# Linear attention and a mixture of experts on eight cores: the last wait of an instruction is carried by the instruction

## What was changed

In each helper of ScalarE, VectorE, GpSimd and the transfer queue the last `wait_ge` ahead of an instruction becomes `._wait_ge(...)` of the instruction itself. An instruction carries one wait; where there are more, the others stay instructions of their own. In some helpers the wait that is carried was not the last one before. Where a helper has several operations, the first carries the wait. The order of the operations stays, and so does TensorE's program. A few of the places, each for many:

```diff
             def exps(s, slot):
...
-                act.wait_ge(b_ready.sem, b_ready.at(s, slot + 1))
...
-                run(dst, src, ACT.Exp, scale=SCALE).then_inc(b_used.sem, 1)
+                run(dst, src, ACT.Exp, scale=SCALE)._wait_ge(b_ready.sem, b_ready.at(s, slot + 1)).then_inc(b_used.sem, 1)
...
             def aggregate(st, mv, st_ready, mv_ready, b):
-                dve.wait_ge(st_ready.sem, st_ready.at(b))
                 for t in range(NT):
                     last = vec.bn_aggr(mv[:, t, :], st[:, t, :])
+                    if t == 0:
+                        last._wait_ge(st_ready.sem, st_ready.at(b))
                 last.then_inc(mv_ready.sem, 1)
...
             def norm0(b):
                 j, n = b // 2, b % 2
-                dve.wait_ge(rs0_ready.sem, rs0_ready.at(b))
-                norm(lambda t: xh[b][:, t, :], lambda t: u_lin[j][:, NT * n + t, :],
-                     mv0[b], rs0[b]).then_inc(xh_ready.sem, 1)
+                first, last = norm(lambda t: xh[b][:, t, :], lambda t: u_lin[j][:, NT * n + t, :], mv0[b], rs0[b])
+                first._wait_ge(rs0_ready.sem, rs0_ready.at(b))
+                last.then_inc(xh_ready.sem, 1)
...
             def combine(b, ep):
...
-                dve.wait_ge(ex_ready.sem, ex_ready.at(b, ep + 1))
                 for i in range(2):
                     k = first + i
                     for t in range(NT):
-                        if k > 0:
+                        if k > 0 and i == 0:
                             dve.wait_ge(acc_ready[t].sem, acc_ready[t].at(b, k))
                         before = x1[b % 2][:, t, :] if k == 0 else acc[:, t, (k - 1) % 2, :]
...
+                        if i == 0 and t == 0:
+                            done._wait_ge(ex_ready.sem, ex_ready.at(b, ep + 1))
+                        elif i == 1:
+                            done._wait_ge(acc_ready[t].sem, acc_ready[t].at(b, k))
+                        done.then_inc(acc_ready[t].sem, 1)
...
             def last_z3():
 
                 dve.wait_ge(rs2_ready.sem, rs2_ready.at(LAST))
-                dve.wait_ge(n2w_ready.sem, n2w_ready.at(LAST))
                 for t in range(NT):
                     last = vec.scalar_tensor_tensor(z3[1][:, t, :], n2w[:, t, :], rs2[:, t:t + 1],
                                                     xb_ln2[LAST][:, t, :], ALU.mult, ALU.add)
+                    if t == 0:
+                        last._wait_ge(n2w_ready.sem, n2w_ready.at(LAST))
                 last.then_inc(z3_ready.sem, 1)
...
             def inverse_root(mv, ve, rs, mv_ready, ve_ready, rs_ready, b):
-                pool.wait_ge(mv_ready.sem, mv_ready.at(b))
-                gp.tensor_scalar(ve[:, :].unsqueeze(2), mv[:, :, 1:2], EPS, None, ALU.add).then_inc(ve_ready.sem, 1)
-                pool.wait_ge(ve_ready.sem, ve_ready.at(b))
-                gp.tensor_tensor(rs[:, :], ve[:, :], half_neg[:, :], ALU.pow).then_inc(rs_ready.sem, 1)
+                gp.tensor_scalar(ve[:, :].unsqueeze(2), mv[:, :, 1:2], EPS, None, ALU.add)._wait_ge(mv_ready.sem, mv_ready.at(b)).then_inc(ve_ready.sem, 1)
+                gp.tensor_tensor(rs[:, :], ve[:, :], half_neg[:, :], ALU.pow)._wait_ge(ve_ready.sem, ve_ready.at(b)).then_inc(rs_ready.sem, 1)
```

More of the change, by code:

```diff
@@ L398, in stack_rows @@
                     sp.wait_ge(b_ready.sem, b_ready.at(b - 3))
-                sp.wait_ge(hi_ready.sem, hi_ready.at(b))
                 rows = [qk_st[i][row:row + ROW_STEP * (HD - 1) + 1:ROW_STEP, :, :, :].rearrange("d h n t -> d (h n t)").bitcast(F32)
                         for row in (ROWS_HI, ROWS_MID, ROWS_LO)]
-                sp.dma_start(rows[0], hl[k][:, 0:3:2, :].bitcast(F32)).then_inc(stack_landed[b].sem, 16)
+                sp.dma_start(rows[0], hl[k][:, 0:3:2, :].bitcast(F32))._wait_ge(hi_ready.sem, hi_ready.at(b)).then_inc(stack_landed[b].sem, 16)
                 sp.wait_ge(lo_ready.sem, lo_ready.at(b))
@@ L408, in maxima_rows @@
             def maxima_rows(b, hf):
-                sp.wait_ge(mlo_ready.sem, mlo_ready.at(b, hf + 1))
                 for r in range(2):
-                    sp.dma_start(q_st[b % 3][ROW_MAX + r:ROW_MAX + r + 1, hf * HH:(hf + 1) * HH, :].bitcast(F32),
+                    first = sp.dma_start(q_st[b % 3][ROW_MAX + r:ROW_MAX + r + 1, hf * HH:(hf + 1) * HH, :].bitcast(F32),
                                  m_hl[hf][:, r, :].bitcast(F32)).then_inc(m_landed[hf].sem, 16)
+                    if r == 0:
+                        first._wait_ge(mlo_ready.sem, mlo_ready.at(b, hf + 1))
             def store(b):
-                sp.wait_ge(y_ready.sem, y_ready.at(b))
-                sp.dma_start(out_v[b, :, :, :], y[b % 2][:, :, :]).then_inc(stored[b].sem, 16)
+                sp.dma_start(out_v[b, :, :, :], y[b % 2][:, :, :])._wait_ge(y_ready.sem, y_ready.at(b)).then_inc(stored[b].sem, 16)
             section(0)
@@ L972, in high_parts @@
                                bias=cut["b_qk"][:, n:n + 1])
+                    if n == 0:
+                        last._wait_ge(qk_ready.sem, qk_ready.at(b))
                 last.then_inc(hi_ready.sem, 1)
             def values(b):
-                act.wait_ge(v_ready.sem, v_ready.at(b))
                 if b == 0:
@@ L1051, in gate_experts @@
                                    scale=gate[:, t, 2 * ep + i:2 * ep + i + 1])
+                        if i == 0 and t == 0:
+                            last._wait_ge(ex_ready.sem, ex_ready.at(b, ep + 1))
                 last.then_inc(gated_ready.sem, 1)
             def norm(dst, src, rs, shift):
-                for t in range(NT):
-                    last = run(dst(t), src(t), ACT.Identity, scale=rs[:, t:t + 1], bias=shift[:, t:t + 1])
-                return last
+                return [run(dst(t), src(t), ACT.Identity, scale=rs[:, t:t + 1], bias=shift[:, t:t + 1])
+                        for t in range(NT)]
             def norm2(b):
                 act.wait_ge(rs2_ready.sem, rs2_ready.at(b))
-                act.wait_ge(sh2_ready.sem, sh2_ready.at(b))
                 if b > 0:
                     act.wait_ge(n2w_ready.sem, n2w_ready.at(b - 1))
-                norm(lambda t: n2[:, t, :], lambda t: acc[:, t, 0, :], rs2, sh2).then_inc(n2_ready.sem, 1)
+                first, last = norm(lambda t: n2[:, t, :], lambda t: acc[:, t, 0, :], rs2, sh2)
+                first._wait_ge(sh2_ready.sem, sh2_ready.at(b))
+                last.then_inc(n2_ready.sem, 1)
             def norm3(b):
                 act.wait_ge(rs3_ready.sem, rs3_ready.at(b))
-                act.wait_ge(sh3_ready.sem, sh3_ready.at(b))
                 if b >= 2:
                     act.wait_ge(stored[b - 2].sem, stored[b - 2].at(0))
-                norm(lambda t: y[b % 2][:, t, :], lambda t: z3[0][:, t, :], rs3[0], sh3).then_inc(y_ready.sem, 1)
+                first, last = norm(lambda t: y[b % 2][:, t, :], lambda t: z3[0][:, t, :], rs3[0], sh3)
+                first._wait_ge(sh3_ready.sem, sh3_ready.at(b))
+                last.then_inc(y_ready.sem, 1)
             x_by_feature(0)
@@ L1244, in denominators @@
-                vec.reciprocal(den_inv[j][:, :], den[j][:, :]).then_inc(den_done.sem, 1)
+                vec.tensor_scalar(den[j][:, :], LIN[j][1][:, 0:4], 1e-6, None, ALU.max)._wait_ge(den_ready.sem, den_ready.at(j)).then_inc(den_max.sem, 1)
+                vec.reciprocal(den_inv[j][:, :], den[j][:, :])._wait_ge(den_max.sem, den_max.at(j)).then_inc(den_done.sem, 1)
             def statistics(src, st, ready):
-                for t in range(NT):
-                    last = vec.bn_stats(st[:, t, :], src(t))
+                first, last = [vec.bn_stats(st[:, t, :], src(t)) for t in range(NT)]
@@ L1249, in statistics @@
                 last.then_inc(ready.sem, 1)
+                return first
             def aggregate(st, mv, st_ready, mv_ready, b):
-                dve.wait_ge(st_ready.sem, st_ready.at(b))
                 for t in range(NT):
                     last = vec.bn_aggr(mv[:, t, :], st[:, t, :])
+                    if t == 0:
+                        last._wait_ge(st_ready.sem, st_ready.at(b))
                 last.then_inc(mv_ready.sem, 1)
             def shift(mv, rs, sh, rs_ready, sh_ready, b):
-                dve.wait_ge(rs_ready.sem, rs_ready.at(b))
@@ L1260, in shift @@
                 vec.scalar_tensor_tensor(sh[:, :].unsqueeze(2), mv[:, :, 0:1], -1.0, rs[:, :].unsqueeze(2),
-                                         ALU.mult, ALU.mult).then_inc(sh_ready.sem, 1)
+                                         ALU.mult, ALU.mult)._wait_ge(rs_ready.sem, rs_ready.at(b)).then_inc(sh_ready.sem, 1)
             def norm(dst, src, mv, rs):
-                for t in range(NT):
-                    last = vec.tensor_scalar(dst(t), src(t), mv[:, t, 0:1], rs[:, t:t + 1],
-                                             ALU.subtract, ALU.mult)
@@ L1267, in norm @@
-                return last
+                return [vec.tensor_scalar(dst(t), src(t), mv[:, t, 0:1], rs[:, t:t + 1],
```

(72 more changed lines are left out.)

168 lines of the change are left out of this document (57 added, 111 removed).

## The program it belongs to

```python
q, k, v = phi(x @ W_q), phi(x @ W_k), x @ W_v        # phi = elu + 1, 64 columns
# causal linear attention: S += k_t v_t^T, z += k_t; o_t = S q_t / max(z.q_t, 1e-6)
x = layernorm(x + o @ W_o)
# the block of the second layer
q_in = rope(x)                                       # 16 heads of 8
q, k, v = q_in @ Wq.T + bq, q_in @ Wk.T + bk, x @ Wv.T + bv
attn = softmax(causal(q k^T / sqrt(8)))
x1 = layer_norm(x + (attn @ v) @ out_w.T + out_b, ln1_w, ln1_b)
gates = softmax(x1 @ gate_w.T + gate_b)
top_gates, top_idx = top_k(gates, 2)                 # of 8 experts
moe = sum(top_gates * (x1 @ expert_w[top_idx].T + expert_b[top_idx]))
x = layernorm(x + layer_norm(x1 + moe, ln2_w, ln2_b))
```

## Where the time went without the edit

| | before |
|---|---|
| time, median of 3 runs | 163.17 us (162.72 to 163.34) |
| span of the profiled execution, slowest core | 161.4 us (cores: 155.5 to 161.4) |
| own time of the profiled execution | not recorded for this kernel |
| instructions in the profile | 3484 |
| TensorE busy | 122.4 us (76%) |
| VectorE busy | 107.2 us (66%) |
| GpSimd busy | 87.2 us (54%) |
| ScalarE busy | 63.9 us (40%) |
| the chain that ended last | TensorE 46%, VectorE 19%, issue 12%, DMA 11%, GpSimd 3%, ScalarE 3% |
| issue in the chain behind 119 us | 22.1% |

### Its profile

How to read it: one execution, slowest core, us unless ns; L and a number is a source line. 1 busy time by engine, 2 the same in 40 slices (tenths; PEclk the granted TensorE clock), 3 DMA queues, 4 the chain that set the end, 5 groups by cost and what they waited for, 6 DMA issues and landing times.

```text
span 161.4 us, 3484 instructions; the slowest of 8 cores (155.5 to 161.4 us)
## 1 busy us (share of the span) xinstructions
PE 122.4 (76%) x970; PEld 97.7 (61%) x970; DVE 107.2 (66%) x318; ACT 63.9 (40%) x148; POOL 87.2 (54%) x113
## 2 busy tenths in 40 slices
PE   5448794499907989969999799999998893987000
PEld 1035461267606879848889588888987672866000
DVE  4100588845799699745948856678677378757971
ACT  0035500230430107662675565582858617124011
POOL 7997008350996008862446723648558775537042
PEclk9999999855895699999999999999999999699655
DMA  4892000005111300240005100000000000100102
GB/s 112 192 289 85 0 0 0 6 5 142 49 40 39 116 6 10 55 144 4 6 8 143 52 4 4 0 8 4 0 8 0 0 6 0 35 0 2 35 0 67
DMA packets 5509, 6.76 MB, mean 42 GB/s; under 512 B 369, under 2 KB 4721, under 8 KB 5362
## 3 DMA queue, kind: packets, MB, share of 16 engines
q1 hardware_dynamic: 5490, 6.54, 14.1%
HBM read 2.74 MB, written 0.52 MB: 20 GB/s over the span
## 4 chain that ended last, share of the span: by engine, by line
PE 46%; DVE 19%; issue 12%; DMA 11%; POOL 3%; ACT 3%; SPq 1%; DVEq 1%; POOLq 1%; ACTq 0%
DMA qk_st<-hl 7%; DMA x_in<-x 5%; PE bank L599 4%; PE bank L727 4%; PE bank L594 4%; PE bank L658 3%; PE bank L637 3%; DVE x_in L1440 2%; PE bank L642 2%; PE bank L591 2%; DVE xh L1265 2%; PE bank L561 2%; PE bank L480 2%; DVE st L1248 2%; DVE mx L1329 2%
## 5 line engine op out<-in xcount | busy, mean ns | idle before, releaser
L1329 DVE TENSOR_REDUCE mx<-bank 128x2 f32<-128x512 f32 (+1 forms) x48 | 31.4, 680 | 6.8 <-PE bank L602 3.3
L1004 ACT ACTIVATE shared<-bank 128x512 f32<-128x512 f32 x48 | 27.6, 594 | 18.0 <-PE bank L637 9.4
L1763 POOL TENSOR_SCALAR_AFFINE_SELECT shared<-shared 128x1024 f32<-128x1024 f32 x16 | 17.5, 1092 | 16.8 <-ACT shared L1004 16.6
L1744 POOL TENSOR_SCALAR ve<-mv 128x2 f32<-128x2 f32 x16 | 3.5, 219 | 38.1 <-DVE mv L1254 37.6
L727 PE MATMUL bank<-w_hl,x_hl 128*128 128x256 f32 x96 | 17.0, 296 | 0.0
L599 PE MATMUL bank<-qk_st 126*128 126x256 f32 x64 | 15.1, 327 | 0.1
L727 PEld LDWEIGHTS bank<-w_hl,x_hl 128*128 128x128 f32 x96 | 14.9, 206 | 0.0
L637 PE MATMUL bank<-qk_st 128*128 128x256 f32 x64 | 14.5, 317 | 0.0
L1265 DVE TENSOR_SCALAR xh<-u_lin,mv,rs 128x128 f32<-128x128 f32 x8 | 11.7, 2611 | 2.2 <-POOL rs L1746 2.2
L594 PE MATMUL bank<-qk_st 126*128 126x128 f32 x64 | 13.1, 330 | 0.0
L591 PE MATMUL bank<-above_b,ident_b 128*128 128x512 bf16 x16 | 6.6, 410 | 8.0 <-DVE mx L1329 5.4
(11 more groups left out here) (148 smaller groups left out, 273.9 us busy)
## 6 DMA issues: line engine op xcount, KB each, us to landing
qk_st<-hl SPq DMA_DIRECT2D x12, 256.0 KB
pack<-params SPq DMA_DIRECT2D x1, 1228.0 KB, 11.5
pack<-params SPq DMA_DIRECT2D x1, 770.0 KB, 12.8
x_in<-x SPq DMA_DIRECT2D x2, 256.0 KB, 5.7
out<-u_lin SPq DMA_DIRECT2D x4, 128.0 KB, 1.9
qk_st<-m_hl SPq DMA_DIRECT2D x16, 8.0 KB
pack<-params SPq DMA_DIRECT2D x1, 160.0 KB, 3.0
shared<-expert_b SPq DMA_DIRECT2D x1, 4.0 KB
```

The source lines that it names most:

```text
L1004: run(dst, src, ACT.Exp, scale=SCALE).then_inc(b_used.sem, 1)
L1329: vec.tensor_reduce(dst, query_bank(b, slot)[:, :].rearrange("p (g x) -> p g x", g=heads), AX.X, ALU.max).then_inc(a_used.sem, 1)
L1763: gp.affine_select(out=blocks, in_=blocks, compare_op=ALU.is_ge, fill=0.0, base=0, pattern=[[0, 2 * G], [1, P]], channel_multiplier=-1).th ...
```

## Forecast, written ahead of the run

The time was taken as a chain of handoffs between engines at the start and above all the end; savings of 2.4 to 2.9, 0.8 to 1.0 and at most 0.3 us summed to 3.2 to 4.2, taken as 3.3: 159.9 us, range 157.4 to 162.4.

## Measured

The edit saved 3.9% of the run time.

The kernel after took 156.8 us (median of 6 runs, 154.7 to 160.3), the kernel before 163.18 us beside it. The ratio is 0.9606, with a 95% interval of 0.9566 to 0.9646: faster by 6.4 us. The runs of the kernel after lie much further apart than those of before (162.44 to 163.34). In four of the six runs after, the profiled one (154.7 us) among them, one half of the chip had a lower granted clock or the time was over 1.5% above the fastest; the ratio is formed without these four. The profiled execution had a span of 153.1 us on its slowest core.

A forecast was written before the change was run, and what follows sets the result against it.

The forecast's parts named there:

- Handoffs behind 119 us: Chain at the end: about 48 handoffs to VectorE, ScalarE or GpSimd, 50 to 60 ns off each, 2.4 to 2.9 us.
- Handoffs before 50 us: Start of the kernel: some 15 to 20 more handoffs shortened, giving 0.8 to 1.0 us.
- At most 0.3 us in the middle: About 50 to 119 us: TensorE nearly always busy, its program and waits unchanged, so at most 0.3 us.
- Some of the sum is lost where another branch ends next: Whole kernel: of the summed 3.2 to 4.2 us some is lost to other branches, so 3.3 us is taken.
- The norm stays blocked behind GpSimd's memsets: Third sequence's norm, 41.77 us: still blocked by two memsets (6.95 us); 60 ns off its wait don't make up 170 ns.
- The 14 gated sums give nothing: Stretch where VectorE is full: sums start 0.26 us apart (3.71 us), waits hide behind the operation before, no gain.
- The feared second norm behind a memset: Strongest way to the other side: shifted starts put another VectorE norm behind a 3.5 us GpSimd memset, kernel takes 164.5 us.

The follow-up runs named there:

- VectorE's part alone: The kernel before with VectorE's program from the kernel after, all other engines as before: 159.46 us against 162.94 us.
- the rest alone: The kernel before with ScalarE, GpSimd and the transfer queue carrying their waits, VectorE keeping them as instructions of their own: 160.2 us, ratio 0.9816.

## Looking back

### Why the prediction was wrong

The main cause of the measured 6.4 us is the one that was forecast: a stand-alone wait that holds adds about 70 ns between the release and the start of the next operation, in one handoff after another. In the last normalisation of the kernel before 90 ns pass from the statistics to the operation that waits for them, after 20 ns; from GpSimd's addition to its root 0.14 us passed before and 70 ns after. The kernel before (163.2 us) with ScalarE's table load made early took 160.7 us; with every stand-alone wait kept there and carried a second time by the operation behind it, 160.1 us, hardly less. With 544 extra waits that never hold put into the kernel after, more than the change took out, the time was 158.6 us; the kernel after took 156.8 us. So it is not the number of instructions for the most part, and not the carrying by itself, but whether a wait that holds has an instruction to itself. The size of the gain was missed: 3.3 us were forecast.

- *Handoffs behind 119 us, 48 of them at 50 to 60 ns, 2.4 to 2.9 us.* The mechanism was right, the size of one too low. The steps at the end shrank by 60 to 70 ns each, and the waits of the kernel before already stood 70 ns apart; 48 times 70 ns are 3.4 us. About 3.1 us were gained behind 119 us: 0.3 us to the gated sums at 125 us (6.1 us before, 5.8 us after, on every core), 1.0 us in the next stage, between cores with the same 3.4 us at the lower clock level (16.94 against 17.96 us), and 1.8 us in the last 16 us. These last went from 15.70 to 13.48 us, of which 0.4 us have another source: one small VectorE product, that of the gates, took 0.55 to 0.58 us on all cores before, as it started behind a product of GpSimd, and 0.18 us after; with the early table load alone, no wait changed at the end, this took the stretch to 15.31 us. The count of 48 was not tested by itself.
- *Handoffs before 50 us, 0.8 to 1.0 us.* Right as far as it can be read: with the table load left where it was, VectorE comes to the norm of the third sequence 1.15 us earlier (28.99 against 30.14 us behind the first transpose), but this stretch differs by up to 0.7 us between kernels in which the same stand-alone waits stay.
- *At most 0.3 us in the middle, because TensorE's own waits stay.* This step failed. From that norm (about 42 us) to 119 us 0.9 us were gained with the table load left late, 76.45 against 77.36 us by the median core; between cores with the same stretches of low clock it was 0.2 to 1.0 us. In the kernel before TensorE was busy for 65.8 of the 69 us from 50 to 119 us, so there were waits left to shorten; which of them got shorter no run shows.
- *Some of the sum is lost where another branch ends next, so 3.3 us.* This step failed too: the stages gained more than the whole sum of 3.2 to 4.2 us, and there was no ground to take anything off. VectorE's part alone brought 3.5 us, the rest alone (early table load and all) 2.7 us, together 6.4 us.
- *Not in the sum at all: the load of ScalarE's function table.* Before, this load of 1.28 us ran behind the wait for the first transposes (10.88 us), after ahead of it (1.06 us). Moved alone it brought 2.2 us (162.94 to 160.72 us). It was in the trace of before, as the 1.3 us between ScalarE's release and its first activation. But it can't be added to the rest: put back behind the wait in the kernel after, the time was 155.91 us, no slower than 156.8 us.
- *Not in the sum either: TensorE's clock.* In one execution of the kernel after four cores need 18.1 us for the stage from 125 to 143 us (of the kernel before), with 6.8 us of it at the lower clock level; the four others have none of it and need 15.5 to 15.6 us. With the table load put back two cores with 3.4 us of it need 16.9 us, so such a stretch costs 1.4 us. The time is that of the slowest core, and in the one execution it is one of the four with the long stretch. The runs after spread over 5.6 us, those of before over 0.9 us; that the clock makes this spread is not shown.
- *The norm stays blocked behind GpSimd's memsets.* Right: it starts 0.09 us behind the memset instead of 0.17 us and lasts 7.02 us (6.95 us before), on all cores of both kernels. *The 14 gated sums give nothing.* Right: 3.70 us against 3.71 us. The feared second norm behind a memset did not come.

Added up, with the table load left late: 1.15 us, 0.9 us and 3.1 us are about 5.2 us of handoffs, where 3.2 to 4.2 us were forecast and then cut to 3.3 us. The first two of these are uncertain by 0.5 us or more each. The rest of the 6.4 us is shared by the table load, the clock and the 0.4 us of the gates; how much each has in the time of the slowest core stays open. Left open too is what takes the slow stretch from some cores and not from others: ahead of it TensorE was busy 2.46 of 4 us on core 5, which got it, and 1.59 us on core 0, which didn't.

The Trainium skill ("Perfetto Trace Analysis", Per-engine timelines) draws the mechanism: an instruction of VectorE or ScalarE is pushed into a wait queue ahead of the engine, and the sequencer goes on; an instruction of the sequencer alone waits in the sequencer, and what stands behind it is fetched and decoded only then. The traces agree: 20 ns from end to start with the wait carried, 90 ns with a wait instruction that holds, and 10 ns more for one ahead of GpSimd's root that doesn't.

### What to carry to other kernels

Count the handoffs of the chain by the waits that stand alone in them: each is worth about 70 ns here, so take the size that the rows show, and do not put a stage at nothing because TensorE seems to fill it: 0.9 us came from there. Where an instruction has several waits, the others still cost 70 ns each in a row behind a release. Look where the automatic table load of the first activation stands: behind a stand-alone wait it lengthened the start stage by 1.5 us, though the time of the whole kernel did not show it. Where cores of one execution differ, read their granted clock stage by stage before a difference is put down to the change.

### What was not expected of the hardware

- The place of a wait decides the place of a table load: 10.88 us behind a stand-alone wait, 1.06 us ahead of a carried one.
- A stand-alone wait that is met already costs 70 ns as well when it stands in a row of them behind a release (with the extra waits, three in 0.23 us from the end of one VectorE product at 143.41 us to the start of the next at 143.64 us), but only 10 ns between GpSimd's addition and its root.
- Small VectorE products between SBUF tiles take three to four and a half times as long in some kernels and not in others. In every case here the slow ones started just behind a GpSimd product of 0.74 us, and those that started ahead of it were not slowed: with this product beside it, the product of the gates took 0.56 us when it started 0.20 us behind it, and 0.18 us when it started 0.06 us ahead. Another (sh) took 0.73 us started 0.03 us behind it with the extra waits, and 0.16 us after.
- A norm that starts 0.16 us behind the first of two GpSimd memsets of 3.5 us lasts as long as both on nearly every core, but on one core of the kernel with the early table load alone it was done in 3.50 us, and that core was 4 us or more ahead of the others in span.
- Cores that run the same program at the same time get different clocks: 0.946 and 149.5 us on core 0, 0.900 and 152.8 us on core 5.
